# A recurrent network's matmul program: a loop over pairs of time tiles, or all 25 tiles written out

## The diff under test

TensorE's program for the recurrence no longer uses `repeat` for its tiles: a Python loop writes out all 25 tiles, with constants where the loop had register values. The buffer that each tile uses, the order of the matmuls, the semaphores and the values waited for stay. The programs of the other four engines stay as they were.

```diff
@@ -915,12 +915,8 @@
                                                     start=(c == 0), stop=(c == GC - 1))
                     last.then_inc(n_done, 1)
 
-            def turn_of(i):
-                for u in range(2):
-                    steps(2 * i + u, u)
-
-            repeat(pe, TILES // 2, turn_of)
-            steps(TILES - 1, 0)
+            for it in range(TILES):
+                steps(it, it % 2)
```

## The program it belongs to

```python
xw = hidden_states @ gru_w_ih.T                  # (32, 100, 256) @ (256, 3072)
def step(h, xw_t):                               # h: (32, 1024)
    hw = h @ gru_w_hh.T                          # (32, 1024) @ (1024, 3072)
    xr, xz, xn = jnp.split(xw_t, 3, axis=-1)
    hr, hz, hnn = jnp.split(hw, 3, axis=-1)
    r = jax.nn.sigmoid(xr + hr)
    z = jax.nn.sigmoid(xz + hz)
    n = jnp.tanh(xn + r * hnn)
    h_new = (1.0 - z) * n + z * h
    return (h_new, h_new)
```

## Baseline

| what | value |
|---|---|
| median of 3 runs | 3467.62 us (3458.16 to 3470.05) |
| the profiled execution | 3468.27 us |
| its span, first to last instruction | 3466.6 us |
| around the span (the difference) | 1.67 us |
| mean granted TensorE clock over the span | 0.939 |
| the recurrence, first L888 to the next stage's first matmul | 825.68 to 2296.74 us, 42% of the span |
| TensorE busy in 825 to 2290 us | 1440.78 of 1465.00 us |

### Profiler output for the unedited kernel

How to read it: one execution, slowest core, us unless ns; L and a number is a source line. 1 busy time by engine, 2 the same in 40 slices (tenths; PEclk the granted TensorE clock), 3 DMA queues, 4 the chain that set the end, 5 groups by cost and what they waited for, 6 DMA issues and landing times. The chain is left out here.

```text
span 3466.6 us, 72626 instructions
## 1 busy us (share of the span) xinstructions
PE 2999.4 (87%) x27712; PEld 1666.6 (48%) x27713; DVE 1422.7 (41%) x3112; ACT 961.4 (28%) x2547; POOL 813.3 (23%) x770
## 2 busy tenths in 40 slices
PE   5999999966999999999999999999899978007698
PEld 3666666643443444344444444458655545006454
DVE  4666666653232323223222222344222226996311
ACT  2555555532111111111111111121122226652111
POOL 1100000000222222222222222242344423004243
PEclk9999999977999999999999999999999989558699
DMA  6000000003000000000000000041122244105143
GB/s 217 23 22 22 22 22 22 22 5 122 23 17 23 17 17 22 16 23 17 23 17 23 17 23 16 23 173 45 39 42 42 42 90 124 55 0 178 53 113 72
DMA packets 81230, 163.26 MB, mean 47 GB/s; under 512 B 12056, under 2 KB 54936, under 8 KB 76408
## 3 DMA queue, kind: packets, MB, share of 16 engines
q1 hardware_dynamic: 56472, 106.67, 9.8%
q0 software_dynamic: 21360, 37.53, 5.0%
q10 hardware_dynamic: 3184, 15.86, 1.2%
HBM read 119.63 MB, written 40.37 MB: 46 GB/s over the span
## 5 line engine op out<-in xcount | busy, mean ns | idle before, releaser
L909 PE MATMUL gru_ps_rz<-whh,scratch 128*32 128x512 f32 x6400 | 707.4, 594 | 0.0
L675 POOL TENSOR_TENSOR scratch<-scratch 128x1024 f32<-128x1024 f32 (+3 forms) x246 | 367.6, 1519 | 820.8 <-DVE stat L689 695.9
L909 PEld LDWEIGHTS gru_ps_rz<-whh,scratch 128*32 128x32 f32 x6400 | 197.8, 110 | 452.0 <-issue 452.0
L914 PE MATMUL gru_ps_n<-whh,scratch 128*32 128x256 f32 x6400 | 363.6, 379 | 0.0
L841 DVE TENSOR_TENSOR scratch<-scratch,gru_state 128x256 f32<-128x256 f32 x100 | 47.0, 470 | 661.1 <-ACT scratch L870 661.1
L524 PE MATMUL att_turned<-ident,att_probs 100*121 100x100 f32 x1536 | 273.3, 288 | 31.0 <-ACT att_probs L357 25.1
L914 PEld LDWEIGHTS gru_ps_n<-whh,scratch 128*32 128x32 f32 x6400 | 208.0, 110 | 180.0 <-issue 59.8
L524 PEld LDWEIGHTS att_turned<-ident,att_probs 100*121 100x121 f32 x1536 | 213.5, 186 | 164.4 <-issue 130.6
L428 DVE TENSOR_REDUCE att_neg_max<-att_score 100x1 f32<-100x361 f32 x512 | 248.2, 526 | 57.6 <-PE att_score L516 57.5
L357 ACT ACTIVATE att_probs<-att_score,att_neg_max 100x361 f32<-100x361 f32 x512 | 261.3, 569 | 9.8 <-DVE att_neg_max L428 9.8
L870 ACT ACTIVATE scratch<-gru_ps_rz 128x512 f32<-128x512 f32 x100 | 59.7, 597 | 720.1 <-PE gru_ps_rz L909 720.1
(11 more groups left out here) (369 smaller groups left out, 4359.9 us busy)
## 6 DMA issues: line engine op xcount, KB each, us to landing
table<-in_w SPq DMA_DIRECT2D x16, 1024.0 KB, 6.8
states<-gru_state SPq DMA_DIRECT2D x100, 128.0 KB
scratch<-states SPq DMA_DIRECT2D x25, 512.0 KB, 3.6
whh<-in_whhT POOLq DMA_DIRECT2D x8, 1536.0 KB, 17.3
att_c_in<-in_ctxT SPq DMA_DIRECT2D x32, 363.0 KB, 2.9
dist_ctx<-in_ctxT SPq DMA_DIRECT2D x32, 363.0 KB, 5.6
align_ctx<-in_ctx_rows SPq DMA_DIRECT2D x32, 363.0 KB
whh<-in_guT ACTq DMA_DIRECT2D x8, 1024.0 KB, 11.8
```

The costliest lines, as they stand in the source:

```text
L675: done = nc.gpsimd.tensor_tensor(last.prod[:, row:row + rows, :], a, b, ALU.mult)
L909: last = nc.tensor.matmul(ps_rz[quarter(q), :], stateT[c % 2][:, quarter(c // 2)], rz_columns(whh, c, q), start=False, stop=(c == GC - 1))
L914: last = nc.tensor.matmul(ps_n[quarter(q), 0:GQ], stateT[c % 2][:, quarter(c // 2)], n_columns(whh, c, q), start=(c == 0), stop=(c == GC - 1))
```

## Expected

The prediction took each recurrence step as only just bound by TensorE, with ten jumps costing 33.7 us (stops plus slow clock); 3468.27 - 33.7 = 3434.6, taken as 3434.5 us, range 3424 to 3448 for 8 in 10 (own range 3424 to 3444).

## Measured

Faster: a run takes 0.97% less time than it did.

The changed kernel takes 3430.47 us in the median of 4 runs (3424.12 to 3435.44), against 3466.22 us (3458.16 to 3470.05, 4 runs) for the kernel before. The medians differ by 35.75 us. The ratio is 0.9903, with a 95% interval of 0.9884 to 0.9922: 33.6 us faster by it, between 27 and 40. The forecast was 3434.5 us in a range of 3424 to 3448.

What follows compares the result with a forecast made beforehand.

Steps and rivals of the forecast that it cites:

- That the ten stops go: TensorE at L888, recurrence: ten unexplained waits, one per jump back, 23.5 us idle together, vanish when written out.
- That the stop is paid whole, since the state's path runs on meanwhile: Jump in the recurrence: VectorE and ScalarE finish the state while TensorE stands, so TensorE alone is on the path.
- The second rival: Recurrence: something now ending within the stop comes to light, half of 33.7 us comes back, 3451 us; 5%.
- What the stop is: TensorE's jump back: the pass's first instruction packet is no longer held and must be fetched, 2.2 to 2.8 us.
- The first rival: L888: the stop belongs to the tile boundary, not the jump, and stays; the change does nothing, 3468 us; 3%.
- The slow clock, five times 1.69 us: Step after five of the ten jumps: TensorE falls from 2.4 to 1.2 GHz for part of it, 8.5 us together.
- The added code at nothing: TensorE's program: 80 more written-out steps cost nothing, needing about as many packets as now, brought ahead of use.
- the rival of straight code that outruns its supply: Written-out recurrence: each of 125 further packets stops TensorE 2.35 us, 294 us in all, 3728 us; 3%.
- The bound of 1.5 us more for the register arithmetic and the separate wait: TensorE's loop steps: these cost nothing, at most 1.5 us more gain, making an upper bound of 35.2 us.
- The stages behind, zero with 5 us either way: After the recurrence: about ten forward jumps may shift in memory, half changing by about 1 us each; taken as zero.
- The total: Whole kernel: 3468.27 us less 33.7 us gives 3434.6 us; 3434.5 us taken.

Runs made afterwards that it cites:

- The one-tile loop: Against the kernel before: TensorE's loop with one tile to a pass, every tile reading tile 0's inputs, 23 jumps back; 3429.57 us, ratio 0.9901.
- the loop of four tiles: Against the kernel before: TensorE's loop with four tiles to a pass instead of two, four jumps back instead of ten; 3447.3 us, ratio 0.9947.
- the first four experiments: Four tiles to a pass (3447.3 us), one tile (3429.57), its control with two tiles on tile 0's inputs (3463.91), written-out tiles with eleven forward jumps (3433.11).
- 28 and with 44 small matmuls: One-tile loop plus 28 or 44 small matmuls a step into a spare bank, passes of 7.0 and 8.0 packets; stops of 2.2 to 2.8 us at all 23 jumps.
- 35 with 68: One-tile loop plus 68 small matmuls a step into a spare bank, a pass of 9.5 packets; stops of 2.2 to 2.8 us at all 23 jumps.

## Looking back

### Why the prediction was right

**That the ten stops go.** Right: no wait without a cause is left at L888, and each step is a plain one (1399.71 us for 98, where 1399.93 was worked out from 14.285 us a step).

**That the stop is paid whole, since the state's path runs on meanwhile.** Right in the sum: 33.96 us came back for 33.7 worked out. The second rival, that part of the gain is given back, falls with the same figure. What remains between steps is the weight load of L897 waiting at most 0.4 us for the state, 99 times after and 89 before; the steps that used to follow a stop now have it too, within their plain length.

**What the stop is.** The prediction read it as a packet that is no longer held, from one packet in one gap. The one-tile loop shows it: with the code held, 23 jumps cost nothing, and lengthening that same loop from 6.4 to 7.0 packets brings a stop at each jump. The first rival, a stop of the tile boundary, falls with the same run, and with the loop of four tiles.

**The slow clock, five times 1.69 us.** Right as a term of the loop of before, if a little large: 1.69 is the largest of the five, and together they are 8.2 us instead of 8.5 (steps of 15.84, 15.99, 15.99, 15.94 and 15.93 us instead of 14.30). Its size can't be carried over: the loop of four tiles had it at one jump of four (1.4 us), and at the others a second, shorter stop cost 0.6 to 0.9 us instead. The tail of a jump has two sources, then, of which the prediction named one. Why the clock falls behind one stop and not behind another of the same length was not tested.

**The added code at nothing.** Right: 100 steps run straight through 131 packets without idle time, so the rival of straight code that outruns its supply falls. The number of packets was taken as that of before, 1.4 to 1.5 a step. It is 1.31, since 16 of the 147 came with the jumps; the prediction did not count them apart, and beyond the stops they cost nothing that the rows show. The bound of 1.5 us more for the register arithmetic and the separate wait came to nothing: written-out steps have 14.27 and 14.30 us as well.

**The stages behind, zero with 5 us either way.** 1169.6 us after, 1169.9 before, and 1168.2 to 1170.1 us over the profiles of before, after and the first four experiments. No run shows the 1 us for each jump from which the 5 us were made.

**The total.** The medians differ by 35.75 us and the ratio makes it 33.6 us; the 33.96 us of the recurrence lie between, and the interval of 27 to 40 us doesn't tell the three apart. The forecast stands 4.0 us above the measured median. Half of that is its start: it went from the profiled 3468.27 us, and the four runs of before have 3466.22 us. The other half is 35.75 us against the 33.8 us that it took off.

### What to carry to other kernels

Look for a line that waits for "issue" as often as its loop jumps, and for packets on the instruction queue during the loop: the one-tile loop, whose code is held, brought none after its first passes. Where they show, either write the loop out or shorten the pass until it is held: a pass of 6.4 packets here was, one of 7.0 wasn't. Written out and with one plain tile to a pass, this recurrence took the same 1400 us, though the one-tile loop ran on the inputs of tile 0, and a correct one would need another way to hand over the inputs. The stop is paid whole here because TensorE is alone on the path while it stands; the jumps of VectorE and ScalarE after each tile fall within plain steps.

### What the runs showed that was not expected

The room that TensorE's loop could use here is smaller than the 128 KiB that the Trainium skill gives (Runtime: NRT & Kernel Launch, Instruction fetch mechanics). The measurement decides: a pass was held at 6.4 packets, about 105 KB, and not held at 7.0, about 115 KB; 8 packets would be 131 KB. What takes the rest, packets being brought ahead or passes that begin in the middle of a packet, the runs don't tell.

A loop that is a little too long is not partly held, either: at 7.0 packets it brought 221 packets for 25 tiles, 8.8 a tile, more than the 7.0 that a pass has. Every loop that isn't held shows such a surplus over its own code written out. It is 16 packets for 10 jumps in the kernel before, 1.6 a jump; 8 for 4 jumps with four tiles, 2.0; and for 23 jumps 46 with 28 and with 44 small matmuls, 2.0, and 35 with 68, 1.5. So a jump to code that isn't held costs packets beyond the pass as well as a stop. The loops with 2.0 a jump are those that stopped a second time behind some jumps; with 1.5 and 1.6 there was no second stop. What makes it 1.5 or 2.0 was not tested.
